# Last layer's two sums of a step alternate on the column halves, a pause of one column, and more supertiles by table

### What does this kernel compute?

```python
# second layer: a 16x16 matrix for each of 8 edge types
A = edge_emb[edge_type].reshape(-1, 16, 16)
msg = jnp.einsum('emh,eh->em', A, features[edge_src])
m = jax.ops.segment_sum(msg, edge_dst, num_segments=n_nodes)
...
# fourth layer: a 16x16 matrix for each of 90 relations, and a scalar e for each edge
h_src = h[src]
e = jnp.concatenate([h_src @ Ws.T, he @ Ws.T, h[dst] @ Ws.T], axis=1) @ Wa.T
msg = jnp.einsum('ei,eio->eo', h_src, W_rel[rel_type]) * e
h_out = jax.ops.segment_sum(msg, dst, num_segments=n_nodes)
```

### What does the change do?

The tile `pause` becomes one column wide. 80 supertiles of the second layer go by table for 72, and 90 of the fourth for 84: 122 steps for 130, and 112 for 118. In the fourth layer the sum of a step's table supertile is issued together with that of its matmul supertile, ahead of the last quarter of the gather, the eight tiles of both in turn, so that the matmuls alternate on the two column halves.

```diff
-LEAD1, DIRECT1, ROWS_AHEAD = 3, 72, 12
-PLAIN, LEAD, DIRECT = 11, 2, 84
+LEAD1, DIRECT1, ROWS_AHEAD = 3, 80, 12
+PLAIN, LEAD, DIRECT = 11, 2, 90
...
-    pause = sb(life, "pause", [P, 128])
+    pause = sb(life, "pause", [P, 1])
...
-            def add_up(k, dst, values, C, *toks):
-                h = k % 2
-                need(pe, *toks)
-                if k >= 2:
-                    pe.wait_ge(*sum_tok[k - 2])
+            def add_up(*supertiles):
+                for k, dst, values, C, toks in supertiles:
+                    need(pe, *toks)
+                    if k >= 2:
+                        pe.wait_ge(*sum_tok[k - 2])
                 for j in range(SUP):
-                    ins = pe.matmul(ps_a[h * WIN:(h + 1) * WIN, 0:C], dst[:, j, :], values[:, j, 0:C], start=j == 0, stop=j == SUP - 1, tile_position=(0, h * WIN))
-                a_tok[k] = c_a.by(ins)
+                    for k, dst, values, C, toks in supertiles:
+                        h = k % 2
+                        ins = pe.matmul(ps_a[h * WIN:(h + 1) * WIN, 0:C], dst[:, j, :], values[:, j, 0:C], start=j == 0, stop=j == SUP - 1, tile_position=(0, h * WIN))
+                        if j == SUP - 1:
+                            a_tok[k] = c_a.by(ins)
+
+            def by_rows(g):
+                return GK[g], dstG[g % 4], table_rows[g % RT], MC, (rows_tok[g], dstg_tok[g])
...
                 if i >= 2:
-                    k = EK[i - 2]
-                    add_up(k, dstP[(i - 2) % 3], msg[(i - 2) % 3], 2 * F, msg_tok[i - 2], dst_tok[i - 2])
-                    put_sums(k)
+                    add_up((EK[i - 2], dstP[(i - 2) % 3], msg[(i - 2) % 3], 2 * F, (msg_tok[i - 2], dst_tok[i - 2])),
+                           *[by_rows(g) for g in after[i - 2][:1]])
+                    put_sums(EK[i - 2])
+                    for g in after[i - 2][:1]:
+                        put_sums(GK[g])
                 if whole:
                     gather(i, 1, 1)
                 if i >= 2:
-                    for g in after[i - 2]:
-                        k = GK[g]
-                        add_up(k, dstG[g % 4], table_rows[g % RT], MC, rows_tok[g], dstg_tok[g])
-                        put_sums(k)
+                    for g in after[i - 2][1:]:
+                        add_up(by_rows(g))
+                        put_sums(GK[g])
```

### Where does the old version spend its time?

The page is one execution under the profiler, slowest core; times in us unless marked ns, Lnnn a source line. Parts: engine busy times, 40 slices in busy tenths (PEclk is TensorE's granted clock), DMA queues, the critical chain, the costliest instruction groups (busy, mean ns, idle before and its releaser), DMA issues. The chain is left out here.

```text
span 3946.9 us, 79724 instructions
## 1 busy us (share of the span) xinstructions
PE 3507.7 (89%) x28788; PEld 2052.9 (52%) x28788; DVE 2834.0 (72%) x6513; ACT 1362.1 (35%) x2982; POOL 2038.1 (52%) x2942
## 2 busy tenths in 40 slices
PE   6888878999999969999999997665999999989997
PEld 4666654544455535555555544323556655555665
DVE  8999983232221238888888876455979999879997
ACT  6999970011100013333333332043222222222222
POOL 1000001882000028888888886045888888888840
PEclk8999998999999979999999998767999999999998
DMA  6444437855245472222222223876222322222322
GB/s 163 62 91 77 77 89 329 329 202 217 114 172 229 195 242 56 60 60 64 61 62 61 60 56 82 290 269 196 54 48 57 58 54 54 49 48 54 57 53 44
DMA packets 471492, 453.47 MB, mean 115 GB/s; under 512 B 355445, under 2 KB 402965, under 8 KB 459959
## 3 DMA queue, kind: packets, MB, share of 16 engines
q1 hardware_dynamic: 394582, 400.92, 33.4%
q0 software_dynamic: 50096, 37.33, 6.5%
q10 hardware_dynamic: 26417, 10.05, 1.0%
HBM read 353.92 MB, written 95.85 MB: 114 GB/s over the span
## 5 line engine op out<-in xcount | busy, mean ns | idle before, releaser
L1842 POOL DMA_INDIRECT rows<-typed_table,ring x576 | 661.2, 1148 | 172.9 <-POOL pause L1844 99.7
L1422 PE MATMUL L_ps<-ring,L_T 128*128 128x448 fp8e4 (+1 forms) x4606 | 675.2, 391 | 43.4 <-DMA ring<-adj 39.7
L2265 PE MATMUL l_ps_g<-ring,h_part 128*128 128x512 f16 x2568 | 640.5, 386 | 15.1 <-DVE l_tyh L2251 9.8
L1422 PEld LDWEIGHTS L_ps<-ring,L_T 128*128 128x128 f16 (+1 forms) x4606 | 329.3, 106 | 374.9 <-issue 64.9
L634 PE MATMUL cells<-keys,lows 128*128 128x147 f16 (+5 forms) x2744 | 373.6, 283 | 118.7 <-DVE keys L595 104.7
L2271 ACT ACTIVATE l_sel<-l_ps_g 128x512 f16<-128x512 f32 x428 | 255.4, 597 | 597.8 <-PE l_ps_g L2266 446.6
L1434 DVE SCALAR_TENSOR_TENSOR L_Y<-L_ps,L_scale,dinvB 128x448 f32<-128x448 f32 x84 | 57.4, 684 | 492.3 <-PE L_ps L1422 492.2
L2233 POOL DMA_INDIRECT ring<-typed_table,l_idxA x336 | 343.7, 1023 | 98.4 <-issue 60.1
L634 PEld LDWEIGHTS cells<-keys,lows 128*128 128x128 f16 x2744 | 287.0, 141 | 202.6 <-DVE keys L595 171.9
L2233 POOL DMA_INDIRECT l_rows<-typed_table,l_idxA x336 | 336.9, 1003 | 101.9 <-issue 62.5
L1904 DVE TENSOR_TENSOR dinvB<-G,tyh 128x1024 f16<-128x1024 f16 x260 | 307.6, 1224 | 104.9 <-ACT G L1891 70.6
(11 more groups left out here) (387 smaller groups left out, 5087.8 us busy)
## 6 DMA issues: line engine op xcount, KB each, us to landing
ring<-adj SPq DMA_DIRECT2D x67, 2744.0 KB, 10.7
adj<-ring SPq DMA_DIRECT2D x14, 2744.0 KB, 9.1
typed_table<-ring SPq DMA_DIRECT2D x49, 765.0 KB
ring_fifth<-src_div_mod_rows SPq DMA_DIRECT2D x130, 256.0 KB
l_krow<-src_div_mod_rows SPq DMA_DIRECT2D x107, 256.0 KB
l_trow<-type_row SPq DMA_DIRECT2D x118, 180.0 KB
attr<-in_he POOLq DMA_DIRECT2D x25, 512.0 KB, 6.6
klast<-last_keys SPq DMA_DIRECT2D x86, 128.0 KB
```

What stands on the lines that cost most here:

```text
L1422: ins = pe.matmul(bank[at:at + rows, 0:CH], d["T"][q][:, k, 0:rows], ring[r][:, k, :], start=n < side, stop=n >= NT - side, tile_position= ...
L1842: r_tok_[g] = r_in[b].by(pool.indirect_dma_start(rows[b][:, j, :], None, t1_dram, bass.IndirectOffsetOnAxis(ap=idxA[:, k * SUP + j:k * SUP ...
L2265: pe.matmul(ps_g[p][:, 0:HE], parts[p][:, j, :], hot[b][:, j, h * HE:(h + 1) * HE], start=j == 0, stop=False)
```

### What were the times without the change?

| | before |
|---|---|
| time, median of 3 | 3944.58 us (3941.17 to 3955.45) |
| profiled execution | 3950.98 us, span 3946.9 us |
| mean granted TensorE clock | 0.943 |
| PE busy | 3507.7 us (89%) |
| DVE busy | 2834.0 us (72%) |
| POOL busy | 2038.1 us (52%) |
| ACT busy | 1362.1 us (35%) |

### Did it help?

Slower: a run takes 8.7% more time than it did.

The changed kernel takes 4301.58 us (median of 10 runs, 4266.37 to 4318.5), the kernel before 3954.24 us beside it: ratio 1.0873, 95% interval 1.0834 to 1.0912. It is 347 us slower. The profiled execution took 4324.2 us (for 3951.0 before, so 373 us more), and the mean granted TensorE clock in it is 0.892, for 0.943 before.

A forecast was written before the change was run, and what follows sets the result against it. GpSimd was taken to set the second layer's end, TensorE with VectorE close behind to bound the fourth. Terms of -5, -50 and -35 us sum to -90 us, less a little for stalls: 3860 us, 8 in 10 between 3812 and 3908.

The forecast's parts named there:

- the price of the narrower memset: GpSimd, second layer: one column for 128 saves about 0.12 us of each 1.74 us fetch, giving 1.55 to 1.62 us.
- a little for the stalls that such interleaved engines add: Whole kernel: an unquantified deduction from the summed saving of 90 us.
- Eight more table supertiles in the second layer: Second layer: 640 fetches take 990 to 1035 us, the eight saved steps are hidden behind GpSimd; -5 us.
- Six matmul supertiles less in the fourth layer: Fourth layer: six become table supertiles, each saving about 8.5 us; -50 us.
- The alternating sums: Fourth layer: overlapping column halves save TensorE 0.5 to 1 us in about 90 steps, counted half for VectorE; -35 us.
- the last quarter of the gather, now later: Fourth layer: coming behind both sums, it frees the one-hots later and can give some saving back to VectorE; no separate size.
- strongest way to the other side: Halves do not overlap, late gather costs +50 us, second-layer fetches at 1.70 us cost +88 us: about 4030 us; slower 0.04.

The follow-up runs named there:

- the copies apart: Kernel before with alternating sums, 256-column pause in the fourth layer, ScalarE's copy and store of table supertile sums behind the eviction of the gather's last quarter: 3903.1 us.

### Why was the prediction wrong?

The prediction was 3860 us, 8 times in 10 between 3812 and 3908, faster than before; the kernel became 347 us slower. The step that failed is the price of the narrower memset. The prediction counted that one column instead of 128 "should save about 0.12 us of each 1.74" that GpSimd spends on a fetch, and that nothing else hangs on that time; for harm to the other engines it took off "a little for the stalls that such interleaved engines add", without a number. The saving was right: an undisturbed fetch follows the last after 1.33 us for 1.44, and the memset's mean fell from 288 to 153 ns. But with the pause of one column alone, everything else as before, the kernel took 4257.8 us for 3958.3, +299 us: that is the main cause of the measured outcome. In the traces with the narrow pause TensorE is held up: its matmuls come one or two at a time, some 0.7 us apart, with nothing visible to wait for, and VectorE and ScalarE stand behind them. In the changed kernel the second layer ends 213.6 us later than before, and what follows up to the end of the fourth layer's steps takes 160.6 us more.

Eight more table supertiles in the second layer were to be hidden behind GpSimd, 640 fetches in "990 to 1035 us", "-5 us". GpSimd's own part came out so: in the changed kernel the fetches, memsets and gaps fill 1154.2 us, or 996.3 us (1.56 us each) without the 157.9 us in which GpSimd waits for TensorE's sums. What was wrong is that GpSimd would set the end; TensorE does. With 128 columns back the 640 fetches fill 1079.6 us, or 1.69 us each, and that layer ends 80 us later than before.

Six matmul supertiles less in the fourth layer, "-50 us": no run shows this size by itself. The changed kernel with 128 columns and the alternation alone differ in them there, and the first is 46 us shorter from the end of the second layer to the end of the fourth (1570.3 and 1616.7 us), but in traces that are the fastest run of the one and the slowest of the other; by their medians, 4138.1 and 4075.7 us, about 17 us are left once the second layer's 80 us are taken off. TensorE is held up in both.

The alternating sums were to save "0.5 to 1 us in about 90 steps", counted half, "-35 us". The halves overlap as assumed, 32 matmuls in 1.05 us for about the same time of 16 before. But with 256 columns, fetches 1.55 us apart, they are worth nothing: VectorE is busy 99.4% with and without them, and the part from the second layer's end to the fourth's takes 1433.2 and 1435.3 us. And with 128 columns, fetches 1.44 us apart, the alternation alone makes the kernel 117 us slower (4075.7 us for 3958.3). There the whole fourth layer is in a state that the kernel before falls into only at times: VectorE busy 80% to 84% and the granted clock 0.88 to 0.92 between 3100 and 3600 us, where the kernel before has 90% to 93% and 0.98 to 1.00 outside of one bad stretch. Widening the pause to 256 columns in that layer, and nothing else, turns the 4075.7 us into 3903.3 us, each on its chip beside 3958.3 and 3960.1 us of before. That ScalarE's new order was to blame was tried and fell: with the copies apart it is 3903.1 us. Why the alternation brings the state on stays open.

The prediction feared that the last quarter of the gather, now later, costs VectorE time: no run showed a cost of it. Its strongest way to the other side, 4030 us, lay in halves that do not overlap, in that late quarter and in fetches at 1.70 us; it did not hold the real one. A sign of that was in the trace of before and was passed over: in the fourth layer TensorE's share falls from 98% to 88% and VectorE's from 91% to 73% between 3400 and 3500 us, while fetches follow each other every 1.44 us and matmuls come two or four at a time behind idle time that nothing explains.

Why the loss is so large is argued, not shown: VectorE's one-hots and products stretch GpSimd's fetches (1.74 us on average in the second layer before, for 1.44 undisturbed), so a busy VectorE keeps the fetches apart; once TensorE is late, VectorE idles, the fetches close up to their shortest distance, and TensorE gets later still. That would make the state hold itself once it is reached, and it fits that the runs are not additive: pause alone +299 us, alternation alone +117 us, all of the change +347 us. Two things stay open. Each run changed the distance of the fetches through the memsets between them, and a wider memset also lengthens VectorE's one-hots (483 ns with one column, 506 with 128, 625 with 256), so the distance itself is not separated from these. And what it is in a fetch that holds TensorE up, its instructions or its signals coming late, is not known; the rows it moves are excluded, since with half of them the narrow pause still took 4317.5 us beside 3960.1 us of before.

### What carries over to other kernels?

A wait that looks idle may be a distance that the kernel needs: before a pause between DMA issues is shortened, look in the trace for the places where it already runs at its shortest, and at what the other engines do there. Idle time with no visible cause on one engine, which comes together with an undisturbed run of another, is such a sign, and one run with a longer pause tells more than a sum of savings: here 256 columns for 128 in the fourth layer gained (3935.9 us on a chip where the kernel before took 4105.4) where one column lost 299 us. Look at the transfers first: at 2445.23 us of the kernel before a sum of the second layer also starts behind 8.05 us of idle time without a visible cause, but there a load of 2744 KB fills the DMA engines, and the rows of six fetches land only up to 2444.9 us. A saving on TensorE is worth only what VectorE leaves of it; in a step in which two engines are near 100%, take the second one's busy time without its waits first.

### What did the runs show of the hardware?

Indirect fetches from GpSimd at a shortest distance of 1.33 to 1.36 us, with memsets of one column between them, go with a TensorE that is held up again and again in both layers (+299 us); at 1.44 us with 128 columns some of the time; at 1.55 us with 256 columns in the fourth layer hardly: the granted clock is 1.00 and VectorE busy 99.4% there from 3100 to 3600 us. Whether the distance or the memset does it, the runs do not separate. The fetch's cost on GpSimd hardly depends on its rows: 0.90 us for 64 partitions and 0.94 us for 128.

In the held-up stretches matmuls come about 0.7 us apart without a visible wait, and a finished product of TensorE releases ScalarE and VectorE 5.5 us later (2160.24 to 2165.78 us, counted from the modelled end), for 1.4 us in a good place of the kernel before:

```profile
2423.92 0.29 PE L1938 MATMUL ps_x<-W,byt 128*64 128x16 f32 x2
...
2425.62 0.22 ACT L1930 ACTIVATE dinvB<-ps_x 128x64 f32<-128x64 f32 x1 [0.98 <-PE ps_x L1938]
```

The Trainium skill, "Runtime: NRT & Kernel Launch", section "Instruction fetch mechanics", says that each engine's sequencer refills its instructions in 16 KiB blocks over a DMA queue of its own, mostly hidden. The profile after agrees on the blocks for one of its two instruction queues (228 packets with 3.74 MB, 16.4 KB each); the packets of the other are 8.2 KB. The transfer of a block is not what is slow: the one inside the held-up stretch, at 2173.1 us, took 0.91 us, and the median of that queue is 1.07 us before and after. Whether a refill is asked for or taken up late, no run shows.

GpSimd's own work can be stretched by VectorE: a fetch that takes 0.94 us undisturbed took 1.88 us beside two products of VectorE (L1904) in the profile after; the fetch before it, within the same products, took its 0.94 us:

```profile
2182.83 0.94 POOL L1842 DMA_INDIRECT rows<-typed_table,ring  x1 [0.27 <-issue]
2182.86 2.36 DVE L1904 TENSOR_TENSOR dinvB<-G,tyh 128x1024 f16<-128x1024 f16 x2 [16.18 <-issue]
...
2184.16 1.88 POOL L1842 DMA_INDIRECT rows<-typed_table,ring  x1 [0.27 <-POOL pause L1844]
```

The Trainium skill, "GPSIMD Engine Reference", section "1. Specifications", names the shared SBUF interfaces for this, with contention where VectorE reads two SBUF inputs; L1904 has two (G and tyh), and the trace agrees for some of the fetches.

The kernel before lies at an edge: the same kernel took 3944.6 to 3960.1 us on three occasions and 4105.4 us (4041.5 to 4131.6) on another chip, where the wider pause kept 3935.9 us. No trace of the kernel before was kept there, so that it lost its time in the same way is argued.
